# First layer's messages: the product formed with features on partitions, intermediates in PSUM, and edge-pair counts taken once per octet with lists for the boundaries

## The chip, the cores and the metric

One core of a Trainium2 chip runs the whole program in one launch. The metric is the device time of one execution in microseconds, from the first to the last instruction of the program with what lies around it, and the runs are given by their median. Engines are named as in the profile: PE is TensorE, PEld its weight loads, DVE is VectorE, ACT is ScalarE, POOL is GpSimd, SP is SyncE, which here issues loads.

## What is computed

Two graph layers over 12,500 nodes of 64 features and 212,500 edges, each followed by a layer norm. The change is in the first layer:

```python
Wxh = x @ Wl.T + bl                       # nodes, 64 features
h = silu(rbf @ Wf1.T + bf1)               # edges
f_ij = h @ Wf2.T + bf2                    # edges: the filters
msg = f_ij * Wxh[j]                       # edges: i = src, j = dst, edges ordered by dst
agg = segment_sum(msg, i)                 # back to nodes, by src
y = layernorm(x + agg) * gamma + beta
x = layernorm(x + y)
...                                       # second layer: weighted messages, MLP, layer norm
```

## The kernel before

The edges come ordered by `dst`. They are worked through in octets of T = 8 tiles of P = 128 edges, 1,024 edges; an octet is one step of the loop, and there are 208 of them, four to one turn of a hardware loop on each engine (S = 4 sets of row buffers). Nodes are counted in NB = 98 blocks of 128. Since edges are ordered by `dst`, the destination nodes of an octet lie within 128 successive rows.

`set_up` (from line 376) loads edges and node features, computes `Wxh` and writes it to memory as three bf16 parts (`part_rows`), and prepares per-edge constants on VectorE. `sorted_messages` (line 787) is the loop. For each octet:

- SyncE loads the edges' `rbf` rows (L824), a broadcast row of relative destinations (L827) and the 128 rows of `Wxh` parts (L831).
- TensorE, in the order of `steady`: `blocks` counts per source block with two products against a triangle and two against its complement (L908, L911), and adds the octet to a table of pairs (source block, destination block) in PSUM with eight products of two columns, at a column read into a register first (L914, L937); `nodes` picks each edge's `Wxh` row by a 0/1 window, eight tiles by three parts (L924), edges on partitions; `inputs` transposes the next octet's `rbf` (L896); `outputs` forms the filters, edges on partitions (L932); `hidden` is the next octet's first filter product, features on partitions (L903).
- ScalarE: the message's high bf16 part (L859), its middle part (L863), a small copy of the 0/1 sides for two octets ahead (L844), the copy `in_t` of the transposed inputs (L849) and `silu` (L854).
- VectorE, in the order of `steady`: the product of filters and picked rows into one of two `msg` buffers (L1023); the next octet's one-hot of source blocks (L968) and window (L974); the rest behind the high part (L1029); small steps on equal blocks (L980 to L985); the low part (L1033); the positions of the next octet's edges in their source block's region (L990 to L1011); and the next octet's filter bias `f_s` (L1016), which waits for `outputs` by semaphore `f2`.
- GpSimd issues eight indirect scatters (L1087) that write the octet's 1,024 rows of three parts into `region_rows`, one region a source block. It waits for the low part (`lw`) and the positions (`po`); ScalarE's high part of the same buffer, four octets on, waits for the scatters to land.

Each engine runs its list in its written order; between engines only semaphores order the work. Those that the prediction speaks of: `tr` (transposed inputs are there), `f2` (output products), `xw` (node products), `m` (product), `hw` (high part). `region_sums` (line 1107) then reads region by region and sums rows to nodes; beside it VectorE turns the table of pairs into lists for the second layer. The rest of the program (`node_update`, `split_x1`, `source_rows`, `run_sums`, `node_mlp`) is not touched. A general path (`messages` and others) is taken only if a flag says that the edges do not fit the sorted one.

Of the kernel before, what the change touches and what calls it, by code (L numbers as in the profile page):

```python
# [6 lines left out]
BF16 = mybir.dt.bfloat16  # L7
# [5 lines left out]
P = 128  # L13
# [32 lines left out]
def program(nc, n_nodes, n_edges, x, src, dst, dst_next, ew, rbf, w, out, wxh_rows, x1_rows, sorted_rows, q_block_row,  # L46
# [13 lines left out]
    with ctx:  # L60
# [85 lines left out]
        ind = edges_space[:, 2 * NT:3 * NT].bitcast(BF16).rearrange("p (n k) -> p n k", k=2)  # L146
# [50 lines left out]
        eps = sb("eps", [P, 1])  # L197
        wts = {k: sb(f"w_{k}", list(a.shape)) for k, a in w.items()}
# [6 lines left out]
        base_block = sb("base_block", [P, NGC * P], I32)  # L205
# [170 lines left out]
        def set_up():  # L376
# [3 lines left out]
            with nc.Block() as block:  # L380
# [100 lines left out]
                def _(e):  # L481
# [45 lines left out]
                    for g in range(GN):  # L527
# [16 lines left out]
                    step(e.tensor_scalar(base_block[:, 0:NG], base_i[:, 0:NG], 7, None, ALU.logical_shift_right))  # L544
                    step(e.tensor_copy(spread, base_block[:, 0:NG]))
                    step(e.tensor_tensor(grouped(below), grouped(hi_d[:, :]),
                                         spread.unsqueeze(2).broadcast_to([P, NG, T]), ALU.subtract))
                    step(e.tensor_scalar(ind[:, :, 0], below, 0.5, None, ALU.is_lt))
                    step(e.tensor_scalar(ind[:, :, 1], below, 0.5, None, ALU.is_ge))
# [9 lines left out]
                    step(e.memset(base[:, :], 0.0))  # L559
# [227 lines left out]
        def sorted_messages():  # L787

            own = stage_sems(0)
            found = carve(0, (S, T * RW // 2), (S, T * D), (2, T, D), (S, PARTS * D // 2), (2, T))  # L790
            rows_f = [a.rearrange("p (t w) -> p t w", t=T) for a in found[0:S]]
            rows_b = [a.bitcast(BF16).rearrange("p (t w) -> p t w", t=T) for a in found[0:S]]
            rbf_s, msg = found[S:2 * S], found[2 * S:2 * S + 2]
            near = [a.bitcast(BF16) for a in found[2 * S + 2:3 * S + 2]]
            sides = [a.bitcast(BF16).rearrange("p (t k) -> p t k", k=2) for a in found[3 * S + 2:3 * S + 4]]
            counts = ps_rank[:, 0:NB * TQ]
            left = rest[:, :].rearrange("p (t d) -> p t d", d=D)
# [3 lines left out]
            tr, ev, h1, si, f2, f1, xw, wi, oh, rk, c1, c2, c3, bs, ww, pr, pr2, po, m, hw, r1, mw, lw, me, ov, st, sd, ba = (  # L801
                own(f"f_{k}") for k in (
                    "tr", "ev", "h1", "si", "f2", "f1", "xw", "wi", "oh", "rk", "c1", "c2", "c3", "bs", "ww",
                    "pr", "pr2", "po", "m", "hw", "r1", "mw", "lw", "me", "ov", "st", "sd", "ba"))
# [9 lines left out]
            with nc.Block() as block:  # L814
# [24 lines left out]
                def _(e):  # L839
                    seed(e, ev, si, hw, mw, sd)  # L840
# [1155 lines left out]
```

## Time and profile before

| what | us |
|---|---|
| median of three timed runs | 4505.93 (4484.11 to 4534.75) |
| the profiled execution | 4534.11 |
| its span, first to last instruction | 4532.1 |
| the loop of `sorted_messages` in it, about | 150 to 3209 |
| `region_sums`, about | 3242 to 3525 |
| node update and the second layer | 3525 to 4532 |

The page gives for the whole span TensorE busy 53%, VectorE 62%, ScalarE 20%, GpSimd 51%; the mean granted TensorE clock was 0.668 of 2.4 GHz, where 0.5 is the lower of its two levels (1.2 GHz). A timeline row reads: start, duration, engine, line, operation, tile written and tiles read, and in brackets how long the engine was idle before it and what ended that wait ("remote": nothing whose record ended near the signal). TensorE's ends are modelled. An f32 product shows as two TensorE instructions in the trace and as one in the order of the program.

### The profile page before, as it was taken

The numbers are of one execution on the slowest core, as the hardware profiler recorded it, in microseconds if no ns is written. First come the engines' busy times: TensorE is split into PE (matmuls) and PEld (weight loads), VectorE is DVE, ScalarE is ACT, GpSimd is POOL, SyncE is SP. The second block draws the span as 40 slices with busy tenths as digits, with TensorE's granted clock in tenths as the row PEclk, the third lists the DMA queues.
The fourth block names the chain that finished last, engine by engine and source line by source line (L and its number), as shares of the span: only waits on it lengthen the run. The fifth ranks groups of instructions, "written<-read, shape, count | busy, mean of one in ns | idle before, by whom it ended". The sixth has DMA issues, their size and how long they took to land. (4 is left out here: it accounts for less than half of the span.)

```text
span 4532.1 us, 63572 instructions
## 1 busy us (share of the span) xinstructions
PE 2382.5 (53%) x20588; PEld 1905.7 (42%) x20589; DVE 2794.0 (62%) x5154; ACT 925.1 (20%) x1879; POOL 2299.4 (51%) x2228
## 2 busy tenths in 40 slices
PE   2454554455455555554455554554366056665775
PEld 2343333343334433443344333343366045555764
DVE  5555555555555555555555555555466899997776
ACT  2111111111111111111111111111111245551002
POOL 0455555555565555555555555555311655555552
PEclk9656666656666666666655656666689555557998
DMA  9322222222222222222222222222379079998993
GB/s 261 86 66 66 67 63 66 63 68 66 61 70 68 65 67 68 66 65 65 63 68 67 63 65 64 68 65 67 125 288 367 23 266 304 306 305 341 410 394 115
DMA packets 249377, 600.59 MB, mean 133 GB/s; under 512 B 100744, under 2 KB 117904, under 8 KB 236688
## 3 DMA queue, kind: packets, MB, share of 16 engines
q1 hardware_dynamic: 177488, 384.38, 27.3%
q0 software_dynamic: 68336, 213.37, 13.0%
q8 instruction: 89, 1.46, 0.1%
q10 hardware_dynamic: 3408, 0.92, 0.1%
q14 instruction: 56, 0.46, 0.0%
HBM read 399.44 MB, written 199.25 MB: 132 GB/s over the span
## 5 line engine op out<-in xcount | busy, mean ns | idle before, releaser
L1087 POOL DMA_INDIRECT region_rows<-x_space,pos x1664 | 1707.3, 1026 | 1387.8 <-DVE x_space L1033 884.5
L903 PE MATMUL ps_th<-in_t,w_wf 128*128 128x512 f32 x416 | 347.5, 931 | 1016.0 <-ACT in_t L849 774.8
L1016 DVE TENSOR_TENSOR f_s<-ps_fx,w_bf 128x512 f32<-128x512 f32 x208 | 143.3, 689 | 1035.9 <-remote 1013.8
L903 PEld LDWEIGHTS ps_th<-in_t,w_wf 128*128 128x128 f32 x416 | 95.9, 285 | 1068.7 <-ACT in_t L849 809.9
L849 ACT COPY in_t<-ps_th 128x512 f32<-128x512 f32 x208 | 122.0, 586 | 1735.2 <-remote 1528.3
L932 PE MATMUL ps_fx<-w_wf,hid_t 128*128 128x128 f32 x1664 | 385.0, 378 | 142.4 <-issue 140.8
L932 PEld LDWEIGHTS ps_fx<-w_wf,hid_t 128*128 128x128 f32 x1664 | 343.5, 290 | 147.8 <-issue 147.2
L914 PEld LDWEIGHTS ps_agg<-x_space,onehot 128*98 128x98 bf16 x1664 | 331.1, 274 | 37.2 <-issue 24.7
L1003 DVE TENSOR_REDUCE rank<-masked 128x8 f32<-128x784 f32 x208 | 327.1, 1572 | 21.4
L911 PE MATMUL ps_rank<-onehot,tri 128*128 128x392 bf16 x416 | 153.0, 462 | 302.7 <-DVE onehot L968 225.1
L914 PE MATMUL ps_agg<-x_space,onehot 128*98 128x2 bf16 x1664 | 298.9, 301 | 0.0
L924 PEld LDWEIGHTS ps_fx<-x_space,window 128*128 128x128 bf16 x4992 | 270.9, 127 | 2.9 <-issue 2.9
L924 PE MATMUL ps_fx<-x_space,window 128*128 128x64 bf16 x4992 | 265.8, 227 | 5.6 <-issue 5.6
L1440 POOL TENSOR_TENSOR agg<-x_space,agg 128x576 f32<-128x576 f32 x131 | 179.2, 1368 | 143.0 <-ACT agg L1420 143.0
L854 ACT ACTIVATE hid_t<-ps_th,w_bf 128x512 f32<-128x512 f32 x208 | 142.9, 687 | 466.2 <-PE ps_th L903 380.2
L1404 PE MATMUL ps_th<-tmp_space,x_space 128*128 128x64 bf16 x2646 | 143.1, 230 | 177.3 <-DVE x_space L1368 177.3
L896 PE MATMUL ps_th<-ident,x_space 128*128 128x128 f32 x832 | 207.2, 394 | 25.1 <-issue 15.1
L1029 DVE TENSOR_TENSOR rest<-x_space 128x512 f32<-128x512 f32 x208 | 143.7, 691 | 111.5 <-ACT x_space L859 111.0
L1404 PEld LDWEIGHTS ps_th<-tmp_space,x_space 128*128 128x128 bf16 x2646 | 128.6, 122 | 192.4 <-DVE x_space L1368 192.4
L999 DVE TENSOR_TENSOR masked<-onehot,base 128x784 f32<-128x784 bf16 x208 | 202.8, 975 | 7.2
L911 PEld LDWEIGHTS ps_rank<-onehot,tri 128*128 128x128 bf16 x416 | 36.9, 117 | 395.7 <-DVE onehot L968 272.2
L1368 DVE TENSOR_SCALAR x_space<-x_space,scalars 128x1152 bf16<-128x1152 bf16 x196 | 194.1, 991 | 6.7 <-DMA x_space<-key_rows 6.6
(243 smaller groups left out, 4705.7 us busy)
## 6 DMA issues: line engine op xcount, KB each, us to landing
tmp_space<-region_rows SPq DMA_DIRECT2D x98, 882.0 KB, 6.4
run_rows<-agg SPq DMA_DIRECT2D x98, 873.0 KB
x_space<-key_rows SPq DMA_DIRECT2D x98, 576.0 KB
x_space<-rbf SPq DMA_DIRECT2D x208, 256.0 KB
rel_bc<-rel_rows SPq DMA_DIRECT2D x208, 256.0 KB
region_rows<-x_space,pos POOLq DMA_INDIRECT x1664
region_rows<-x_space SPq DMA_DIRECT2D x1, 14259.0 KB, 73.0
x_space<-part_rows SPq DMA_DIRECT2D x208, 48.0 KB
```

What stands on the lines that cost most here:

```text
L896: last = e.transpose(ps_t[:, t * P:(t + 1) * P], rbf_s[j][:, t * P:(t + 1) * P], ident[:, :])
L903: e.matmul(ps_h[:, :], wts["wf1"][:, :], in_t[:, :], start=True, stop=True).then_inc(h1, 1)
L911: e.matmul(counts, tri[:, :], onehot_n(j % 2)[:, :, t:t + TQ], start=False, stop=(t + TQ == T))
L914: last = e.matmul(ps_pairs[0:NB, bass.ds(b, 2)], onehot_n(j % 2)[:, :, t], sides[j % 2][:, t, :], start=False, stop=False)
L924: last = e.matmul(ps_x[:, t * D:(t + 1) * D], window_t[:, j % 2, t * P:(t + 1) * P], near[j][:, c * D:(c + 1) * D], start=(c == 0), stop=( ...
L932: last = e.matmul(ps_f[:, t * P:(t + 1) * P], hid_t[:, t * P:(t + 1) * P], wts["wf2"][:, :], start=True, stop=True)
L999: e.tensor_tensor(masked_n, onehot_n(j % 2), base[:, :].unsqueeze(2).broadcast_to([P, NB, T]), ALU.mult).then_inc(ww, 1)
L1003: e.tensor_reduce(rank8[:, :], masked_n.rearrange("p n t -> p t n"), AX.X, ALU.add).then_inc(pr, 1)
L1087: e.indirect_dma_start(out=region_rows, out_offset=bass.IndirectOffsetOnAxis(ap=pos[j][:, t:t + 1], axis=0), in_=rows_f[j][:, t, :], in_of ...
L1368: e.tensor_scalar(which[n % 2], key_bc[b % KB][:, (n % 2) * U * P:(n % 2 + 1) * U * P], node_1, None, ALU.is_equal).then_inc(oh, 1)
L1404: last = e.matmul(ps_rows[n % 2][:, t, :], which[n % 2][:, t * P:(t + 1) * P], x1_parts[:, n // 2, c, :], start=(c == 0), stop=(c == PARTS ...
L1440: e.tensor_tensor(left[n % 3], msg[n % 2], rows_b[n // 2 % OB][:, half(n), 0:D], ALU.subtract).then_inc(r1, 1)
```

## The change

- **Features on partitions.** The node products swap their operands: three parts of `near` are the weights, and four tiles of the window stream as 512 columns into one half of the partitions; six products in place of 24. `outputs` becomes one product of 512 columns with `wf2` as weights. The filter bias moves from VectorE (`f_s`, L1016) to ScalarE, as a per-partition bias of an activation. VectorE's product is then 128 x 512 with features on partitions, in SBUF, and TensorE transposes it back (`back`, four transposes) into PSUM.
- **PSUM homes.** The message `msg` lives in PSUM (`ps_cnt`), single in place of double; the rest `left` too (`ps_agg[1]`); the running base of the counts is in `ps_rank`, behind the counts, so `blocks` waits until the positions have read it (`ww` in place of `bs`).
- **Pair counts.** Each octet is counted at its first destination block: two products of 392 columns in place of eight of two, with weights made on VectorE per octet (`block_of_octet`, 196 comparisons), and one product of eight columns that lists the source blocks of edges past the boundary (`moved`). The register load and the copies of `sides` go. `region_sums` turns the sums and the lists into the table (`pair_counts`, six VectorE steps and two products).
- **Set-up** makes `moved` and `octet_blocks` in place of `base_block` and `ind`.

```diff
@@ sorted_messages, ScalarE @@
-                    def which_side(i, j):
-                        e.wait_ge(rk, count_of(i, j, 2))
-                        e.copy(sides[j % 2], ind[:, tiles(i, j), :]).then_inc(sd, 1)
+                    def filters(i, j):
+                        e.wait_ge(m, count_of(i, j, 1))
+                        e.wait_ge(f2, count_of(i, j))
+                        e.activation(filters_t, ps_f[:, :], ACT.Identity, bias=wts["bf2_col"][:, 0:1]).then_inc(fe, 1)
                     def high_part(i, j):
                         e.wait_ge(sc[j], i * (16 * T) + 16 * T)
-                        e.wait_ge(m, count_of(i, j))
-                        e.copy(rows_b[j][:, :, 0:D], msg[j % 2]).then_inc(hw, 1)
+                        e.wait_ge(bk, count_of(i, j))
+                        e.copy(rows_b[j][:, :, 0:D], msg).then_inc(hw, 1)
                             parts(i, j)
-                            after(which_side, i, j, 2)
                             after(inputs, i, j, 2)
+                            after(filters, i, j)
                             after(hidden, i, j, 2)
@@ sorted_messages, TensorE @@
-                        e.wait_ge(bs, count_of(i, j, 1))
+                        e.wait_ge(ww, count_of(i, j, 1))
...
-                        e.wait_ge(sd, count_of(i, j))
-                        for t in range(T):
-                            last = e.matmul(ps_pairs[0:NB, bass.ds(b, 2)], onehot_n(j % 2)[:, :, t], sides[j % 2][:, t, :],
-                                            start=False, stop=False)
+                        e.wait_ge(ob, count_of(i, j))
+                        for t in range(0, T, TQ):
+                            e.matmul(ps_pairs[0:NB, 0:NB * TQ], block_of_octet[j % 2][:, 0, :], onehot_n(j % 2)[:, :, t:t + TQ],
+                                     start=False, stop=False)
+                        last = e.matmul(ps_pairs[0:NB, NB * TQ:PAIRS], block_of_octet[j % 2][:, 1, :], moved[:, tiles(i, j)],
+                                        start=False, stop=False)
...
-                        for t in range(T):
+                        for h in range(2):
                             for c in range(PARTS):
-                                last = e.matmul(ps_x[:, t * D:(t + 1) * D], window_t[:, j % 2, t * P:(t + 1) * P],
-                                                near[j][:, c * D:(c + 1) * D], start=(c == 0), stop=(c == PARTS - 1))
+                                last = e.matmul(ps_x[h * D:(h + 1) * D, :], near[j][:, c * D:(c + 1) * D],
+                                                window_half(j, h), start=(c == 0), stop=(c == PARTS - 1))
...
-                        e.wait_ge(f1, count_of(i, j, 1))
+                        e.wait_ge(fe, count_of(i, j, 1))
                         e.wait_ge(si, count_of(i, j))
+                        e.matmul(ps_f[:, :], wts["wf2"][:, :], hid_t[:, :], start=True, stop=True).then_inc(f2, 1)
+
+                    def back(i, j):
+                        e.wait_ge(hw, count_of(i, j, 1))
+                        e.wait_ge(r1, count_of(i, j, 1))
+                        e.wait_ge(m, count_of(i, j))
                         for t in range(T // 2):
-                            last = e.matmul(ps_f[:, t * P:(t + 1) * P], hid_t[:, t * P:(t + 1) * P],
-                                            wts["wf2"][:, :], start=True, stop=True)
-                        last.then_inc(f2, 1)
+                            last = e.transpose(ps_cnt[:, t * P:(t + 1) * P], product[:, t * P:(t + 1) * P], ident[:, :])
+                        last.then_inc(bk, 1)
@@ sorted_messages, VectorE @@
+                        e.tensor_tensor(block_of_octet[j % 2][:, :, :], iota[:, None, 0:NB].broadcast_to([P, 2, NB]),
+                                        octet_blocks[:, bass.ds(i * S + j, 1), :].rearrange("p g k -> p (g k)").unsqueeze(2)
+                                        .broadcast_to([P, 2, NB]), ALU.is_equal).then_inc(ob, 1)
-                    def filters(i, j):
-                        e.wait_ge(m, count_of(i, j, 1))
-                        e.wait_ge(f2, count_of(i, j))
-                        e.tensor_tensor(f_s[:, :, :], ps_f[:, :].rearrange("p (t d) -> p t d", d=D),
-                                        wts["bf2"][:, None, :].broadcast_to([P, T, D]), ALU.add).then_inc(f1, 1)
                     def products(i, j):
-                        e.wait_ge(hw, count_of(i, j, 2))
-                        e.wait_ge(f1, count_of(i, j))
+                        e.wait_ge(bk, count_of(i, j, 1))
+                        e.wait_ge(fe, count_of(i, j))
                         e.wait_ge(xw, count_of(i, j))
-                        e.tensor_tensor(msg[j % 2], ps_x[:, :].rearrange("p (t d) -> p t d", d=D), f_s[:, :, :],
-                                        ALU.mult).then_inc(m, 1)
+                        e.tensor_tensor(product, ps_x[:, :], filters_t, ALU.mult).then_inc(m, 1)
@@ region_sums, VectorE @@
+                    def pair_counts():
+                        step(e.tensor_reduce(by_octet, ps_pairs[0:NB, 0:NB * TQ].rearrange("p (n t) -> p n t", t=TQ), AX.X, ALU.add))
+                        step(e.tensor_scalar(late, ps_pairs[0:NB, NB * TQ:PAIRS], -1.0, None, ALU.add))
...
```

One octet's stretch of TensorE's list, in the loop, before. Names: `onehot` holds the source blocks, `ps_agg` the pair table, `ps_fx` the picked rows and the filters, `ps_th` the transposed inputs and the hidden values.

```order
L937 ISA
L937 TENSOR_LOAD base_block
L937 ISA x2
L908 MATMUL ps_rank<-onehot,not_tri 128x392 x2
L911 MATMUL ps_rank<-onehot,tri 128x392 x2
L914 ISA
L914 MATMUL ps_agg<-x_space,onehot 98x2 x8
L924 MATMUL ps_fx<-x_space,window 128x64 x24
L896 MATMUL ps_th<-ident,x_space 128x128 x4
L932 MATMUL ps_fx<-w_wf,hid_t 128x128 x4
L902 REGISTER_ALU
L903 MATMUL ps_th<-in_t,w_wf 128x512
```

The same stretch of TensorE's list now.

```order
L921 MATMUL ps_rank<-onehot,not_tri 128x392 x2
L924 MATMUL ps_rank<-onehot,tri 128x392 x2
L927 MATMUL ps_agg<-onehot,block_of_octet 98x392 x2
L929 ISA
L929 MATMUL ps_agg<-edges_space,block_of_octet 98x8
L939 MATMUL ps_fx<-window,x_space 64x512 x6
L909 MATMUL ps_th<-ident,x_space 128x128 x4
L946 MATMUL ps_fx<-hid_t,w_wf 128x512
L915 REGISTER_ALU
L916 MATMUL ps_th<-in_t,w_wf 128x512
L953 MATMUL ps_cnt<-ident,rest 128x128 x4
```

The many small products have become few wide ones, the register load is gone, and four transposes of the product (`rest` is its tile) stand at the end, behind the next octet's hidden product.

One octet of ScalarE's list, in the loop, before: the message's two parts, the copy of the sides, the inputs and the hidden values.

```order
L859 CAST x_space<-x_space 128x8x64
L863 CAST x_space<-rest 128x8x64
L844 ISA
L844 COPY x_space<-edges_space 128x16
L848 REGISTER_ALU
L849 COPY in_t<-ps_th 128x512
L854 ACTIVATE hid_t<-ps_th,w_bf 128x512
```

And now.

```order
L868 CAST x_space<-ps_cnt 128x8x64
L872 CAST x_space<-ps_agg 128x8x64
L852 REGISTER_ALU
L853 COPY in_t<-ps_th 128x512
L863 ACTIVATE f_s<-ps_fx,w_bf_col 128x512
L858 ACTIVATE hid_t<-ps_th,w_bf 128x512
```

The parts are read from PSUM, the copy of the sides is gone, and the filters (`f_s`) of the next octet stand between the inputs and the hidden values of the octet after it.

## Rows read from the trace of the kernel before

**Rows 1.** Stretch view, the loop; PE, PEld, DVE, ACT, POOL busy us.
```profile
core 0: us, PE busy (x) PEld busy (x) DVE busy (x) ACT busy (x) POOL busy (x), PEclk, DMA share, GB/s
150.00:3209.00 3059.00, 1573.75 (x10348) 1183.89 (x10345) 1671.83 (x3727) 531.60 (x1033) 1695.41 (x1652) 0.62 0.23 65
```

**Rows 2.** One line's view, VectorE's product L1023: durations in ns, first and last start.
```profile
L1023 DVE TENSOR_TENSOR x_space<-ps_fx,f_s x208: 691/692/693, 149.9 to 3208.6; 128x512 f32<-128x512 f32 x104
```

**Rows 3.** Waits in the loop: us in total, times, longest.
```profile
ACT in_t L849 <- remote: 1528.3, 105, 17.5
DVE f_s L1016 <- remote: 1013.8, 100, 12.0
POOL region_rows L1087 <- DVE x_space L1033: 884.5, 117, 24.9
```

**Rows 4.** Timeline, a long period: start, us, engine, line [idle before <-releaser].
```profile
1462.76 0.69 DVE L1023 TENSOR_TENSOR x_space<-ps_fx,f_s 128x512 f32<-128x512 f32 x1
...
1465.92 1.44 PE L924 MATMUL ps_fx<-x_space,window 128*128 128x64 bf16 x24
...
1467.17 1.09 PE L896 MATMUL ps_th<-ident,x_space 128*128 128x128 f32 x4
...
1468.06 1.91 PE L932 MATMUL ps_fx<-w_wf,hid_t 128*128 128x128 f32 x8
...
1469.47 0.98 POOL L1087 DMA_INDIRECT region_rows<-x_space,pos  x1 [0.30 <-issue]
...
1478.47 0.98 POOL L1087 DMA_INDIRECT region_rows<-x_space,pos  x1 [0.30 <-issue]
1479.23 0.59 ACT L849 COPY in_t<-ps_th 128x512 f32<-128x512 f32 x1 [13.52 <-remote]
...
1479.87 2.08 PE L903 MATMUL ps_th<-in_t,w_wf 128*128 128x512 f32 x2 [9.90 <-issue]
...
1481.48 0.69 DVE L1016 TENSOR_TENSOR f_s<-ps_fx,w_bf 128x512 f32<-128x512 f32 x1 [10.53 <-remote]
...
1482.27 0.69 DVE L1023 TENSOR_TENSOR x_space<-ps_fx,f_s 128x512 f32<-128x512 f32 x1
```

**Rows 5.** Timeline, the short period behind it.
```profile
1483.77 0.69 DVE L1029 TENSOR_TENSOR rest<-x_space 128x512 f32<-128x512 f32 x1
...
1486.66 1.00 POOL L1087 DMA_INDIRECT region_rows<-x_space,pos  x1 [7.21 <-DVE x_space L1033]
1486.68 1.10 PE L896 MATMUL ps_th<-ident,x_space 128*128 128x128 f32 x4
...
1487.81 0.59 ACT L849 COPY in_t<-ps_th 128x512 f32<-128x512 f32 x1 [2.59 <-PE ps_th L896]
...
1490.34 0.69 DVE L1016 TENSOR_TENSOR f_s<-ps_fx,w_bf 128x512 f32<-128x512 f32 x1
...
1491.11 0.69 DVE L1023 TENSOR_TENSOR x_space<-ps_fx,f_s 128x512 f32<-128x512 f32 x1
```

**Rows 6.** Timeline, GpSimd alone, first issues of two successive octets.
```profile
1516.72 0.99 POOL L1087 DMA_INDIRECT region_rows<-x_space,pos  x1 [8.92 <-DVE x_space L1033]
...
1527.89 0.98 POOL L1087 DMA_INDIRECT region_rows<-x_space,pos  x1 [0.30 <-issue]
```

**Rows 7.** Timeline, TensorE alone, at the lower clock.
```profile
1512.21 0.86 PE L908 MATMUL ps_rank<-onehot,not_tri 128*128 128x392 bf16 x2
1512.87 0.85 PE L911 MATMUL ps_rank<-onehot,tri 128*128 128x392 bf16 x2
```

**Rows 8.** Groups of the loop by line: count | busy us, mean ns | idle before.
```profile
L1029 DVE TENSOR_TENSOR rest<-x_space 128x512 f32<-128x512 f32 x207 | 143.0, 691 | 110.7 <-ACT x_space L859 110.1 <-issue 0.6
L1016 DVE TENSOR_TENSOR f_s<-ps_fx,w_bf 128x512 f32<-128x512 f32 x207 | 142.6, 689 | 1035.9 <-remote 1013.8 <-issue 22.1
...
L859 ACT CAST x_space<-x_space 128x512 bf16<-128x512 f32 x207 | 127.2, 614 | 164.3 <-DVE x_space L1023 159.9 <-issue 4.0
...
L968 DVE TENSOR_TENSOR onehot<-edges_space,block_iota 128x784 bf16<-128x784 bf16 x207 | 115.2, 556 | 0.0
```

More of the change, by code:

```diff
@@ L204, in program @@
         base_i = sb("base_i", [P, NGC * P], I32)
-        base_block = sb("base_block", [P, NGC * P], I32)
+        block_of_octet = [sb(f"block_of_octet{u}", [P, 2, NB], BF16) for u in range(2)]
         sorted_i, local_i, near_i = (sb(f"{k}_i", [P, 1], I32) for k in ("sorted", "local", "near"))
@@ L789, in sorted_messages @@
             own = stage_sems(0)
[L790 removed]
+            found = carve(0, (S, T * RW // 2), (S, T * D), (S, PARTS * D // 2))
             rows_f = [a.rearrange("p (t w) -> p t w", t=T) for a in found[0:S]]
             rows_b = [a.bitcast(BF16).rearrange("p (t w) -> p t w", t=T) for a in found[0:S]]
[L793 to L795 removed]
+            rbf_s = found[S:2 * S]
+            near = [a.bitcast(BF16) for a in found[2 * S:3 * S]]
             counts = ps_rank[:, 0:NB * TQ]
[L797 removed]
+            base_ps = ps_rank[:, NB * TQ:NB * (TQ + 1)]
+            filters_t, product = f_s[:, :, :].rearrange("p t d -> p (t d)"), rest[:, :]
+            window_half = lambda j, h: window_t[:, j % 2, :].rearrange("p (q h n) -> p h q n", h=2, n=P)[:, h, :, :]
+            msg, left = (a[:, 0:T * D].rearrange("p (t d) -> p t d", d=D) for a in (ps_cnt, ps_agg[1]))
             masked_n = masked[:, :, :].rearrange("p t n -> p (t n)").rearrange("p (n t) -> p n t", t=T)
@@ L944, in steady @@
                             after(hidden, i, j)
+                        back(i, j)
                     inputs(0, 0)
@@ L957, in _ @@
                     last.then_inc(f_all, 1)
-                    e.matmul(ps_pairs[0:NB, 0:NBP], zeros[:, 0:NB], zeros[:, 0:NBP], start=False, stop=True).then_inc(f_zero, 1)
+                    e.matmul(ps_pairs[0:NB, 0:PAIRS], zeros[:, 0:NB], empty, start=False, stop=True).then_inc(f_zero, 1)
                 @block.vector
@@ L1043, in steady @@
                         after(positions, i, j)
-                        after(filters, i, j)
                     block_onehot(0, 0)
@@ L1161, in _ @@
                     for b in range(NB):
+                        if b == COUNTS - 2:
+                            e.wait_ge(d_, n_pairs)
+                            e.matmul(ps_table[0:NB, 0:NB], by_octet, ident[0:NB, 0:NB], start=True, stop=False)
+                            e.matmul(ps_table[0:NB, 0:NB], late_counts, ident[0:NB, 1:NB + 1], start=False, stop=True).then_inc(pt, 1)
                         if b == STARTS - 2:
```

84 lines of the change are left out of this document (52 added, 32 removed).

## The prediction

> **What bounds the kernel now.** I read the stretch view first, to see which engine fills the loop of the first layer's messages. None does: of 3059 us VectorE is busy 1672, GpSimd 1695, TensorE 1574 and ScalarE 532 [rows 1]. So something waits. The product at line 1023 opens an octet's round on VectorE; its 208 starts run from 149.9 to 3208.6 us, 3058.7 / 207 = 14.78 us an octet [rows 2].
>
> The view of waits says where: VectorE sat 1013.8 us ahead of the filter add `f_s` in 100 waits, so about 10.1 us in every second octet, ScalarE 1528 us ahead of the copy `in_t`, and GpSimd 884.5 us for the finished rows [rows 3]. The first two are ended by "remote": no engine's record ends near enough to the signal to be named.
>
> The timeline shows two kinds of period. A long one takes 1482.27 - 1462.76 = 19.51 us [rows 4]. By the records TensorE has done the node products (L924), the transposes (L896) and the output products (L932) by 1469.97. Yet ScalarE's `in_t`, which needs those transposes, starts at 1479.23, and `f_s`, which needs L932, at 1481.48. GpSimd meanwhile issues scatter after scatter, the last ending at 1479.45. In the short period the same transposes end at 1487.78 and `in_t` starts at 1487.81; there GpSimd was idle for 7.21 us up to 1486.66, so through the node products as well [rows 5]. That period is 1491.11 - 1482.27 = 8.84 us [rows 4, 5]. So the bound is a signal of TensorE that arrives some 10 us late when its node products fall into GpSimd's issues. It is the signal and not the arithmetic: the hidden product L903, behind L932 in TensorE's order, had run 1.6 of its 2.08 us before `f_s` was let go.
>
> My reading is that TensorE's completions queue up: each matmul and each weight load must be reported, the node products put 48 reports into 1.44 us, and GpSimd's issues slow their way out. This is inferred from two timelines.
>
> **The change part by part.** TensorE: L908, L911, L914, L924, L896, L932 and L903 are 2+2+8+24+4+8+2 = 50 matmuls an octet (an f32 product counts twice). After it: blocks 4, pair counts 3, nodes 6, transposes 4, outputs 2, hidden 2, new transposes back 4, together 25. Reports are halved, and the node products send 12 in place of 48. They also stream more: at the lower clock two products of 392 columns come 0.66 us apart from the next two [rows 7], so 0.84 ns a column. Nodes become 6 x 512 columns, 2.58 us; pair counts 0.7; blocks 1.3; the two sets of transposes 1.1 each; outputs and hidden, both now 512 columns of f32 like L903, 2.08 each [rows 4]. The sum is 10.9 us an octet at 1.2 GHz, and about half of that at 2.4; the granted clock of the loop was 0.62 on the mean [rows 1].
>
> VectorE: it loses `f_s` (0.69 us and a hand-off, 0.77 in [rows 5]) and gains 196 block comparisons; 784 take 0.556 [rows 8], so 0 to 0.56, and I take 0.25. Sources in PSUM cost it nothing extra: L1016 reads PSUM in 689 ns, L1029 SBUF in 691 [rows 8]. The added wait: the message now returns through TensorE before ScalarE's high part. Product 0.72, transposes 1.1, high part 0.61 [rows 8], hand-offs 0.2: `rest` can start 2.65 us after the product's start, where it started after 1.50 [rows 4, 5]. VectorE has 0.25 of new work to fill in, so it idles 0.9. Its round becomes 8.84 - 0.77 + 0.25 + 0.9 = 9.2 us. Behind the waiting `rest` stand the low part and the positions, and GpSimd waits for both; but that is latency, taken up by four row buffers.
>
> ScalarE: the filters come (0.69, as on VectorE), the small copies of `sides` go. Its 532 us [rows 1] are 2.6 us an octet and become at most 3.3: hidden under VectorE's round. If that cover went, the 0.69 would stand between output products and product, on the chain.
>
> GpSimd: the same eight scatters. Two octets' first issues stand 1527.89 - 1516.72 = 11.17 us apart when nothing holds it [rows 6], while eight undisturbed issues, spaced (1478.47 - 1469.47) / 7 = 1.286, take 10.29 [rows 4]. This is what is late next.
>
> The sum, if the late signal goes: VectorE's 1013.8 us leave, 3059 - 1014 = 2045 or 9.8 us an octet, which is below GpSimd's pace; so GpSimd sets 208 x 11.17 = 2323. The loop gains 3059 - 2323 = 736. Set-up trades equal numbers of small VectorE steps, 0. The new pair-count steps in the region sums, six small ones, are bounded by 0 (hidden) and six of some 1 us; the longer latency of the last octet adds 2 to 3. I take 6 for all of it. The profiled execution ran 4534.1 us: 4534.1 - 736 + 6 = 3804. That execution is 28 us above the median of the timed runs, 4505.93; I forecast 3800. This case's own range: 10.29 an octet gives 4534 - 919 + 6 = 3621; 12.5, where the three near-equal engines keep missing each other, gives 4534 - 459 + 6 = 4081.
>
> **The rivals.** First, half the lateness survives, since half the reports do: 507 of the 1014 us stay. The loop is 3059 - 507 = 2552, the time 4534 - 507 + 6 = 4033. For it: the blocks' and new back transposes' reports still run under GpSimd's issues, and now in every octet. Against: the short period sends its 50 matmuls and nothing is late.
>
> Second, the lateness stays whole and keeps its alternation; then `f_s` and everything else was beside it and the time is 4530, no change. For it: the releaser is unnamed, so the cause could sit wholly in GpSimd's transfers.
>
> Third, slower: the lateness follows what TensorE streams, and the node products' columns go from 24 x 64 = 1536 to 6 x 512 = 3072. Place: between node products and the release of filters and product. Price: 10.1 us become 20.2 in each second octet, another 1014, so 4534 + 1014 = 5548. It decides against the change from the point where the lateness of the mean octet exceeds today's 1014 / 208 = 4.9 us. The same end comes if every octet is late as the long one is: 208 x 19.51 = 4058, and 5533. Against it stands the L903 row. The Trainium skill (Perfetto Trace Analysis, section "Tensor Engine Instruction") says that the end of a TensorE record is an estimate and that the signal's travel lies outside it; by that rule 1469.97 need not be when the products ended, and the array itself could have been slow, which is this rival. The trace speaks against it as far as L903's start can be trusted.
>
> That the sorted path would not be taken any more, and the general one run instead, I hold below 1 in 100.
>
> **How the numbers follow.** Lateness gone, GpSimd bound: 0.52. Half survives: 0.24. Alternation unchanged: 0.08. Slower: 0.16. About 1% (45 us) is what a measurement here can tell from no change. Faster: 0.52 + 0.24 and 0.02 of the unchanged case, 0.78; within 1%: 0.05; slower: 0.16 + 0.01 = 0.17. The range starts at the first case's lower end, 3630, and reaches to 4540, over the half-surviving and the unchanged case; outside are the slower case and a little below. Within the likeliest case it is 3620 to 4080.
>
> **What would show it.** Right: in the loop GpSimd waits little for finished rows and its scatters stand 10.3 to 11.2 us an octet; VectorE's filter wait is gone and no wait of over 5 us "remote" stands ahead of ScalarE's `in_t` or filters; the product's starts are 11 to 11.5 us apart; `rest` waits for ScalarE's high part some 0.9 us. Wrong: waits of about 10 us remain ahead of `in_t`, or of the product, in every second octet (second rival) or in every one (third); or TensorE is full at the lower clock and GpSimd still waits.

## The result, and the profile after

The changed kernel took 4295.7 us (median of 10 runs, 4282 to 4376) against 4517.3 us of the kernel before: a ratio of 0.952, 95% interval 0.949 to 0.955, so 4.8% faster. The ratio leaves out one execution in a slower state, the one of 4376 us. The forecast was 3800. Its profiled execution ran 4295.6 us with a span of 4293.4.

Stretch view of the loop after; columns as in [rows 1]:
```profile
150.00:2966.00 2816.00, 1393.68 (x5169) 663.38 (x5169) 1589.93 (x3729) 635.99 (x1034) 1638.87 (x1651) 0.72 0.25 71
```
One line's view, VectorE's product, now L1040 (answers to [rows 2]):
```profile
L1040 DVE TENSOR_TENSOR rest<-ps_fx,f_s x208: 691/692/693, 150.6 to 2965.7; 128x512 f32<-128x512 f32 x104
```
The loop is (2965.7 - 150.6) / 207 = 13.60 us an octet, was 14.78. It lost 3058.7 - 2815.1 = 243.6 us, which is the whole gain of the profiled execution. Ahead of it are 0.7 us more, behind it 1327.7 us against 1323.5.

View of waits in the loop after, total us, times, longest (answers to [rows 3]):
```profile
ACT in_t L853 <- remote: 960.3, 93, 17.4
POOL region_rows L1101 <- DVE x_space L1049: 700.5, 109, 25.0
...
DVE rest L1040 <- ACT f_s L863: 456.4, 72, 13.0
```
The late signals are still there: 960 us ahead of `in_t` in place of 1528, up to 17.4 us at a time, and GpSimd still waits 700 us for rows.

Timeline of the changed kernel, a long period of 978.31 - 956.58 = 21.7 us and, from 978.31, a short one of 9.6 (answers to [rows 4, 5]):
```profile
956.58 0.69 DVE L1040 TENSOR_TENSOR rest<-ps_fx,f_s 128x512 f32<-128x512 f32 x1 [0.48 <-issue]
...
958.49 0.59 ACT L868 CAST x_space<-ps_cnt 128x512 bf16<-128x512 f32 x1 [2.76 <-PE ps_cnt L953]
...
959.02 0.84 PE L939 MATMUL ps_fx<-window,x_space 128*64 128x512 bf16 x6
...
959.80 0.66 PE L909 MATMUL ps_th<-ident,x_space 128*128 128x128 f32 x4
...
964.16 0.70 SPq L839 DMA_DIRECT2D x_space<-part_rows  x1
...
972.04 0.57 DVE L1017 TENSOR_REDUCE run<-ps_rank 128x98 f32<-128x392 f32 x1 [10.69 <-issue]
...
973.05 0.98 POOL L1101 DMA_INDIRECT region_rows<-x_space,pos  x1 [0.30 <-issue]
...
977.04 0.59 ACT L853 COPY in_t<-ps_th 128x512 f32<-128x512 f32 x1 [16.55 <-remote]
...
978.31 0.69 DVE L1040 TENSOR_TENSOR rest<-ps_fx,f_s 128x512 f32<-128x512 f32 x1 [1.74 <-ACT f_s L863]
...
981.52 0.33 SPq L839 DMA_DIRECT2D x_space<-part_rows  x1
...
983.94 0.66 PE L909 MATMUL ps_th<-ident,x_space 128*128 128x128 f32 x4
...
984.36 0.98 POOL L1101 DMA_INDIRECT region_rows<-x_space,pos  x1 [10.32 <-DVE x_space L1049]
...
984.63 0.59 ACT L853 COPY in_t<-ps_th 128x512 f32<-128x512 f32 x1 [1.92 <-PE ps_th L909]
```
Read what each signal of TensorE releases. The transposes L909 are over by the records at 960.46; `in_t` starts at 977.04. The counts' signal reaches VectorE's L1017 at 972.04, though the products behind the blocks ran at 959.02. GpSimd scatters with no break but the usual 0.30 us between two issues until 974.03; that run began at 943.11 and holds 24 scatters, three octets' worth. Of the loop's 110 such runs 62 hold 16 scatters and 17 hold 24. In the short period GpSimd is idle for 10.32 us, and `in_t` follows its transposes by 0.03 us. SyncE shows the same: its issue of the node rows takes 0.70 us in the long period and 0.33 in the short one.

Groups of the changed kernel's loop by line, count | busy us, mean ns | idle before (answers to [rows 8]):
```profile
L1045 DVE TENSOR_TENSOR ps_agg<-ps_cnt,x_space 128x512 f32<-128x512 f32 x207 | 144.8, 700 | 355.9 <-ACT x_space L868 263.0 <-issue 92.9
L1040 DVE TENSOR_TENSOR rest<-ps_fx,f_s 128x512 f32<-128x512 f32 x208 | 143.8, 692 | 535.2 <-ACT f_s L863 456.4 <-issue 78.7
...
L1017 DVE TENSOR_REDUCE run<-ps_rank 128x98 f32<-128x392 f32 x207 | 115.3, 557 | 177.2 <-issue 177.0
```
The last of these, in the kernel before (idle time by what ended it, us, times):
```profile
L994 DVE TENSOR_REDUCE run<-ps_rank x208: 553/556/567, 144.8 to 3203.5; 128x98 f32<-128x392 f32 x104
its engine sat idle before it (us, times) until:
  issue: 63.8, 19
```
That is VectorE's ledger. Its idle time ahead of filters and product fell from 1035.9 [rows 8] to 535.2, 500.7 less. Ahead of the row parts' subtraction it rose from 110.7 [rows 8] to 355.9, 245.2 more: that one now waits for the transposes back. Ahead of the counts it rose from 63.8 to 177.0, 113.2 more. Its busy time fell by 1671.8 - 1589.9 = 81.9. Together -500.7 + 245.2 + 113.2 - 81.9 = -224 of the 244; the other 20 are in small waits.

### The profile page after: what moved, and what is told of

Its sections match the earlier page's. It is cut to its first block and busy times, and to the rows that moved or that the text cites. A ratio compares the mean times of both kernels' runs of the same rounds, so it can differ in the third digit from the quotient of the medians.

```text
span 4293.4 us, 52515 instructions
## 1 busy us (share of the span) xinstructions
PE 2205.5 (51%) x15392; PEld 1383.3 (32%) x15392; DVE 2713.5 (63%) x5160; ACT 1030.1 (24%) x1879; POOL 2230.6 (52%) x2228
## 5 line engine op out<-in xcount | busy, mean ns | idle before, releaser
L1040 DVE TENSOR_TENSOR rest<-ps_fx,f_s 128x512 f32<-128x512 f32 x208 | 143.8, 692 | 535.2 <-ACT f_s L863 456.4
L953 PE MATMUL ps_cnt<-ident,rest 128*128 128x128 f32 x832 | 197.7, 384 | 439.5 <-DVE rest L1040 267.6
L1045 DVE TENSOR_TENSOR ps_agg<-ps_cnt,x_space 128x512 f32<-128x512 f32 x208 | 145.5, 700 | 357.4 <-ACT x_space L868 264.6
L953 PEld LDWEIGHTS ps_cnt<-ident,rest 128*128 128x128 f32 x832 | 134.2, 194 | 666.4 <-issue 666.4
L939 PE MATMUL ps_fx<-window,x_space 128*64 128x512 bf16 x1248 | 236.2, 498 | 0.0
L1438 PE MATMUL ps_th<-tmp_space,x_space 128*128 128x64 bf16 x2646 | 144.8, 231 | 177.0 <-DVE x_space L1402 177.0
L1017 DVE TENSOR_REDUCE run<-ps_rank 128x98 f32<-128x392 f32 x208 | 115.8, 557 | 181.3 <-issue 177.0
L946 PE MATMUL ps_fx<-hid_t,w_wf 128*128 128x512 f32 x416 | 219.2, 609 | 0.0
L1022 DVE TENSOR_TENSOR masked<-onehot,ps_rank 128x784 f32<-128x784 bf16 x208 | 202.0, 971 | 7.1
L1534 DVE TENSOR_TENSOR x_space<-x_space,iota_rep 128x3328 bf16<-128x3328 bf16 x98 | 187.4, 1912 | 3.6 <-DVE x_space L1530 0.2
L1454 ACT CAST agg<-x_space 128x576 bf16<-128x576 f32 x196 | 131.8, 673 | 218.7 <-DVE x_space L1410 218.6
L1277 DVE TENSOR_TENSOR x_space<-edges_space,iota_rep 128x2304 bf16<-128x2304 bf16 x98 | 133.0, 1357 | 81.1 <-ACT edges_space L1173 80.9
```

The lines of the kernel that those rows point to most:

```text
L939: last = e.matmul(ps_x[h * D:(h + 1) * D, :], near[j][:, c * D:(c + 1) * D], window_half(j, h), start=(c == 0), stop=(c == PARTS - 1))
L946: e.matmul(ps_f[:, :], wts["wf2"][:, :], hid_t[:, :], start=True, stop=True).then_inc(f2, 1)
L953: last = e.transpose(ps_cnt[:, t * P:(t + 1) * P], product[:, t * P:(t + 1) * P], ident[:, :])
L1022: e.tensor_tensor(masked_n, onehot_n(j % 2), base_ps.unsqueeze(2).broadcast_to([P, NB, T]), ALU.mult).then_inc(ww, 1)
L1045: e.tensor_tensor(left, msg, rows_b[j][:, :, 0:D], ALU.subtract).then_inc(r1, 1)
L1438: last = e.matmul(ps_rows[n % 2][:, t, :], which[n % 2][:, t * P:(t + 1) * P], x1_parts[:, n // 2, c, :], start=(c == 0), stop=(c == PARTS ...
```

## The experiments

Every run has a recorded span. The kernel before ran in each call of runs; it took 4366 to 4372 us on the chips of the first and fourth call and 4515 to 4537 on the others, so times are set against the kernel before of their own call. The changed kernel itself ran only where the kernel before took 4517 and 4523. If it keeps its ratio of 0.952, it takes 4157 to 4163 us where the kernel before takes 4366 to 4372; this is an estimate that no run checked. So read e1 to e4 and e13 to e16 by their ratio, and not by their octets against its 13.60. Octet: (last - first start of the product) / 207. `in_t`: ScalarE's wait there for "remote" in the loop. A dash: none worth a row in that view, no interval from a single run, or (e8) not read.

| run | edit | before us | this us | ratio (95%) | octet us | `in_t` us |
|---|---|---|---|---|---|---|
| e1 | node products in 24 | 4372 | 4543 | - | 14.78 | 1478 |
| e2 | thin load | 4372 | 4231 | - | 13.25 | 911 |
| e3 | before, 8 node products | 4372 | 4165 | - | 12.98 | 1025 |
| e4 | GpSimd issues the load | 4372 | 4116 | 0.943 (0.939-0.947) | 12.73 | 689 |
| e5 | half the scatters | 4515 | 3569 | - | 9.03 | - |
| e6 | loads from ScalarE | 4515 | 4308 | 0.951 (0.944-0.958) | 13.70 | 912 |
| e7 | GpSimd yields twice | 4515 | 3982 | 0.881 (0.876-0.887) | 12.08 | 811 |
| e8 | e6 and e7 | 4515 | 3989 | 0.883 (0.877-0.888) | - | - |
| e9 | three plain pauses | 4537 | 4027 | - | 12.15 | - |
| e10 | e7, 24 node products | 4537 | 4085 | - | 12.54 | 1425 |
| e11 | before, one yield | 4537 | 4089 | 0.901 (0.897-0.905) | 12.60 | 1360 |
| e12 | one yield | 4537 | 3993 | 0.879 (0.876-0.882) | 12.12 | 858 |
| e13 | three pauses, 64 columns | 4366 | 4241 | 0.976 (0.967-0.985) | 13.24 | 887 |
| e14 | three pauses, 320 | 4366 | 4109 | 0.944 (0.936-0.952) | 12.65 | 843 |
| e15 | one pause, 832 | 4366 | 4090 | - | 12.54 | 845 |
| e16 | two pauses, 320 | 4366 | 4226 | - | 13.23 | 957 |
| e17 | two pauses, 832 | 4523 | 3954 | 0.875 (0.868-0.883) | 11.88 | 948 |
| e18 | the changed kernel again | 4523 | 4307 | 0.954 (0.946-0.961) | 13.73 | 955 |

**Count, load or scatters (e1 to e4).** The trace of after had added a suspect: the stalls began where SyncE issued the broadcast load of the relative numbers among GpSimd's scatters. e1 cuts the node products:
```
-                                last = e.matmul(ps_x[h * D:(h + 1) * D, :], near[j][:, c * D:(c + 1) * D],
-                                                window_half(j, h), start=(c == 0), stop=(c == PARTS - 1))
+                                last = e.matmul(ps_x[h * D:(h + 1) * D, q * P:(q + 1) * P], near[j][:, c * D:(c + 1) * D],
+                                                window_half(j, h)[:, q, :], start=(c == 0), stop=(c == PARTS - 1))
```


> The changed kernel, but the six node products of 512 columns are 24 of 128 columns again: the same columns, 18 more matmuls and weight loads per octet. Report theory (mine, on record: TensorE's completion reports queue up): lateness returns to what it was before the change or exceeds it, the loop goes from 13.6 us per octet back to 14.8 or more, 4550 us or more. Load theory (TensorE's and SyncE's signals are both held up when the broadcast load of the relative numbers is issued while GpSimd issues its scatters): the number of matmuls does not matter, 13.4 to 14.0 us per octet, 4260 to 4380 us. Scatter theory (GpSimd's scatters alone hold them up): the same as the load theory.

View of waits, e1's loop:
```profile
ACT in_t L853 <- remote: 1478.0, 103, 16.8
DVE rest L1041 <- ACT f_s L863: 1051.3, 100, 12.8
```
14.78 us an octet, and waits of the size of [rows 3]. With the same columns, 18 more matmuls and 18 more weight loads the changed kernel has the old lateness back; in this one run it is 4% slower than the kernel before of its call. So the number of TensorE's instructions counts, and the load theory's 13.4 to 14.0 was wrong.

e2 loads one row in place of 128 copies of it:
```
-e.dma_start(rel_bc[j % 2][:, :], q[bass.ds(i * S + j, 1), :].broadcast_to([P, T * P])).then_inc(rl[j], 16)
+e.dma_start(rel_bc[j % 2][0:1, :], q[bass.ds(i * S + j, 1), :]).then_inc(rl[j], 16)
```


> The changed kernel, but the load of the relative numbers in each octet brings one row of 2 KB to one partition instead of to all 128 (the other partitions keep the numbers of the first two octets, loaded once ahead of the loop: the node rows that the products use are left wrong; positions and scatters are as they were). Its place in SyncE's queue, its waits and its signal stay. Load theory: the 10-us waits for remote signals go, the products come 11.0 to 11.8 us apart at GpSimd's pace, 4296 - 208 x 2 to 2.6 = 3750 to 3900 us. Scatter theory and report theory: nothing changes, 4250 to 4340 us.

13.25 us an octet, 911 us of late signals and 4231 / 4372 = 0.968 of the kernel before, no better than the change itself: the load's data is not the cause.

e3 takes the kernel before with `near[j][:, 0:D]` alone in its node products:

> The kernel before the change, but with one of the three parts of the node rows in the node products, 8 matmuls instead of 24 per octet (the middle and low parts are left out of the sums). Report theory: 32 matmuls and weight loads fewer... that is 16 matmuls and 16 weight loads fewer per octet, so most of the lateness goes, periods of 19.5 us vanish, 11.2 to 12.5 us per octet, 3800 to 4060 us. Load theory and scatter theory: the two kinds of period remain (about 10 and 19.5 us), at most the 1 us of TensorE per octet goes, 4330 to 4530 us.

12.98 us, 207 us below the kernel before of its call. That is the 1 us an octet which the load theory allowed at most, so the time alone does not rule that theory out, and it is above the report theory's 11.2 to 12.5. VectorE's late wait for the output products fell to 443 us from 1013.8 on the first chip, and 1025 us stay ahead of `in_t`: fewer instructions seem to shorten the lateness, and they do not end it.

In e4 GpSimd's program calls the load ahead of each octet's scatters, and SyncE's does not:

> The changed kernel, but GpSimd issues the broadcast load of the relative numbers itself, ahead of the scatters of the octet two before, so that this load no longer falls among the scatters by SyncE's hand; all work is done. Load theory: the stall of SyncE and TensorE goes; GpSimd has one more issue of about 1 us per octet on its 10.3 us, so 11.3 to 12.5 us per octet, 3820 to 4070 us. If what matters is the broadcast's 128 reads meeting the scatters in the DMA queues, whoever issues it: as now or worse, 4250 to 4500 us. Report theory: 4296 us or somewhat more by GpSimd's added issue, up to 4500 us.

12.73 us is above the load theory's range, and the ratio of 0.943 is little better than the change's own 0.952. It made me look at GpSimd's own run of scatters, in which this load is a break of other work; that the break is what helped is not shown here.

**A backlog that passes when GpSimd stops (e5 to e8).** The new theory: completions of TensorE pass slowly while GpSimd issues scatters, and at once when it stops. e5 is `for t in range(0, T, 2)` around the scatter, with the waits on its signals halved:

> The changed kernel with four of the eight scatters of each octet left out (half of the message rows are not written; the regions are zeroed ahead of the loop, which adds some 100 us to the set-up, so the distance of the products is what counts and not the total). Backlog theory (new: while GpSimd issues scatters, TensorE's completions pass at some 0.4 to 0.7 us per matmul or weight load, and when it stops the whole backlog passes within a microsecond; a wait for TensorE thus lasts until GpSimd's run of scatters ends): the runs are half as long, so the waits are at most half as long and rarer, 9.6 to 11 us per octet instead of 13.6. Report theory (the number of reports alone): 13 to 14 us per octet, as the matmuls are the same. If GpSimd's own pace were the bound: it falls from 10.3 to 5.2 us per octet, and the loop to the undisturbed 9.5 us.

One line's view, e5's product:
```profile
L1045 DVE TENSOR_TENSOR rest<-ps_fx,f_s x208: 690/691/693, 365.7 to 2234.6; 128x512 f32<-128x512 f32 x104
```
View of ScalarE's waits, e5's loop:
```profile
ACT in_t L858 <- PE ps_th L914: 206.9, 183, 2.4
```
9.03 us an octet with the same 25 matmuls, and what ends `in_t`'s wait is again the record of the transposes, after 1.1 us on the mean. The time is below the 9.6 to 11 of the backlog theory and nearest to the 9.5 of the last rival, but the waits decide: no late signal is left, and in the changed kernel GpSimd's pace was not the bound, as it waited 700 us for rows. With runs of four scatters and a gap behind each there is no lateness.

e6 moves the three `dma_start` of an octet into ScalarE's program, behind the steps whose waits cover theirs:

> The changed kernel with all three loads of an octet (rbf, relative numbers, node rows) issued by ScalarE instead of SyncE, at points where their waits have long been met; SyncE does nothing in the loop. Load theory (SyncE's loads begin the stall): the stalls go, 11.2 to 12 us per octet, 3790 to 3960 us at the first chip's pace. Backlog theory: SyncE's instructions no longer take turns with TensorE's completions and the loads are no longer 5 us late, but the backlog stays as long as GpSimd scatters: 12.3 to 13.5 us per octet. Report theory: 13.6 us per octet, no change.

13.70 us: SyncE's loads are not the cause, and the backlog theory's 12.3 to 13.5 fell too, with its guess that SyncE takes turns with TensorE.

e7 lets GpSimd yield:
```
+                        e.wait_ge(f2, count_of(i, j) + 1)
                         e.sem_inc(s_go, 1)
                         for t in range(T):
+                            if t == T // 2 and not last:
+                                e.wait_ge(bk, count_of(i, j) + 1)
+                                e.sem_inc(s_go, 1)
```


> The changed kernel, but GpSimd waits, ahead of each octet's eight scatters, for TensorE's filter products of the next octet, and after four of them for its transposes back of the next octet: two pauses per octet in which the backlog can pass. Backlog theory: the waits of ScalarE for TensorE (960 us in the loop) shrink to less than 300 us while GpSimd waits more; its 10.3 us of scatters plus two pauses of 0.5 to 1.5 us make 11.5 to 13 us per octet. Report theory and load theory: the pauses only take time from GpSimd, 13.6 us per octet or more, up to 16.

12.08 us, 0.881 of the kernel before, where the change alone gave 0.952: waits added to a busy engine are worth more than the change. ScalarE's 811 us at `in_t` did not fall to 300; VectorE's wait for the filters fell to 177.0.

> Both of the last two edits: ScalarE issues the loads and GpSimd yields twice per octet. Backlog theory: the better of the two or below, 11.3 to 12.5 us per octet. Load theory: as with the loads on ScalarE alone plus the pauses, 11.5 to 13. Report theory: 13.6 or more.

3989 against 3982: the loads' place adds nothing here either.

**Is it the silence, or the order? (e9 to e12).** e9 waits for nobody:
```
                         for t in range(T):
+                            if t in (2, 4, 6):
+                                e.memset(tmp_space[:, 0:832], 0.0).then_inc(f_pause, 1)
```


> The changed kernel, but GpSimd clears a scratch tile of 832 columns (about 0.7 us) ahead of the third, fifth and seventh scatter of each octet: three pauses in its issues that wait for nobody. Backlog theory: GpSimd's not issuing is enough, the backlog passes in the pauses: GpSimd's 10.3 us plus 3 x 0.8 make 12.3 to 13.3 us per octet, against 13.6. If it were GpSimd's being busy at all, or the order that the waits of the yielding kernel set: 14.5 to 16 us per octet. Report theory: 13.6 or more.

Groups of e9's loop, GpSimd:
```profile
L1107 POOL DMA_INDIRECT region_rows<-x_space,pos x1637 | 1603.3, 979 | 438.3 <-issue 346.2 <-POOL tmp_space L1106 66.7 <-DVE x_space L1049 25.4
L1106 POOL MEMSET tmp_space<- 128x832 f32 x614 | 502.4, 818 | 0.0
```
View of ScalarE's waits, e9's loop:
```profile
ACT in_t L853 <- issue: 271.8, 142, 2.4
...
ACT in_t L853 <- PE ps_th L909: 122.3, 64, 3.0
```
The "remote" waits ahead of `in_t` are down to one of 2.9 us, and GpSimd's only wait for rows is the first, 25.4 us. GpSimd is never short of work: it is the bound, with its pauses counted, at 12.15 us where 12.3 to 13.3 was forecast. TensorE's burst still runs among scatters, four in a row:
```profile
1505.08 1.04 POOL L1107 DMA_INDIRECT region_rows<-x_space,pos  x1 [0.17 <-POOL tmp_space L1106]
...
1508.44 0.66 PE L909 MATMUL ps_th<-ident,x_space 128*128 128x128 f32 x4
...
1509.00 0.98 POOL L1107 DMA_INDIRECT region_rows<-x_space,pos  x1 [0.30 <-issue]
1509.13 0.58 ACT L853 COPY in_t<-ps_th 128x512 f32<-128x512 f32 x1 [1.32 <-issue]
```
`in_t` follows its transposes by 0.03 us. So pauses in the scatters are enough; TensorE need not be kept out of their way by the order of the work.

> The yielding kernel (two pauses of GpSimd per octet, 12.08 us per octet) with the node products cut into 24 of 128 columns again. Backlog theory: the reports are many only where they meet scatters; part of them still do, so the 18 added matmuls cost less than the 1.18 us they cost without the yields, 12.2 to 13.0 us per octet. Report theory: they cost 1.2 us as before or more, 13.3 to 14.8.

12.54 against 12.08: 18 more matmuls cost 0.46 us an octet where GpSimd yields; e1 had cost 14.78 - 13.60 = 1.18 without. Both differences are across chips and e1 and e10 ran once. By the ratios to the kernel before, e10 stands at 0.900 against e7's 0.881, and e1 at 1.039 against 0.952, which says the same more strongly.

e11 is the kernel before with the first of e7's two waits, e12 the changed kernel with the same:

> The kernel before the change with one edit: GpSimd waits, ahead of each octet's scatters, for the filter products of the next octet. Backlog theory: one pause per octet at the end of TensorE's burst lets the 50 reports pass, the alternation of 10 and 19.5 us goes, 11.5 to 13.5 us per octet instead of 14.78, 3840 to 4260 us. Report theory: 50 reports per octet are as many as before, 14.5 to 16 us per octet.

> The changed kernel with only the first of the two pauses: GpSimd waits ahead of each octet's scatters for the filter products of the next octet, and not in the middle for the transposes back. Backlog theory: ScalarE's wait for the filters and inputs ends as with two pauses, but the transposes back, which the changed kernel added between the product and the row parts, are late by what is left of the scatters: 12.3 to 13.5 us per octet, between the two. Report theory: 13.6 or more.

One wait takes the kernel before to 0.901, below the 0.952 of the whole change: most of what 50 matmuls an octet cost, they cost by meeting the scatters. Its 12.60 us are 0.48 above e12's, so some cost stays. In the changed kernel it gives 12.12, as much as two waits; the later pause was not needed.

**How long a silence (e13 to e18).** The same pauses, shorter or fewer:

> Three pauses per octet, each a clear of 64 columns instead of 832 (0.1 to 0.2 us instead of 0.82). If a break in the row of scatters is enough: GpSimd's 10.3 us plus 3 x 0.2 to 0.4, 11.0 to 11.6 us per octet. If the backlog needs time (its 50 reports at the rates seen in the gaps, about 0.5 us): the late waits come back, 12.5 to 13.6 us per octet.

> Three pauses per octet of 320 columns (about 0.35 us). If a break is enough: GpSimd's pace, 11.3 to 11.9 us per octet. If the backlog needs half a microsecond: partly late, 11.8 to 13 us per octet.

> One pause per octet of 832 columns (0.82 us), ahead of the fifth scatter. If the backlog forms again in each run of four scatters: waits of up to 5 us remain, 11.5 to 13 us per octet with alternating periods. If one pause per octet is enough: GpSimd's pace, 11.1 to 11.4.

> Two pauses per octet of 320 columns (about 0.35 us), ahead of the fourth and the seventh scatter. If short breaks are enough: 11.0 to 11.6 us per octet. If not: 12 to 13.6 us with alternating periods.

Timeline of GpSimd, a pause in e13:
```profile
1502.22 0.98 POOL L1107 DMA_INDIRECT region_rows<-x_space,pos  x1 [0.30 <-issue]
1503.18 0.19 POOL L1106 MEMSET tmp_space<- 128x64 f32 x1
1503.53 0.98 POOL L1107 DMA_INDIRECT region_rows<-x_space,pos  x1 [0.16 <-POOL tmp_space L1106]
```
The same in e9:
```profile
1503.14 0.97 POOL L1107 DMA_INDIRECT region_rows<-x_space,pos  x1 [0.30 <-issue]
...
1504.10 0.82 POOL L1106 MEMSET tmp_space<- 128x832 f32 x1
...
1505.08 1.04 POOL L1107 DMA_INDIRECT region_rows<-x_space,pos  x1 [0.17 <-POOL tmp_space L1106]
```
Between two scatters lie 1503.53 - 1503.20 = 0.33 us in e13, hardly more than the usual 0.30, and 1505.08 - 1504.11 = 0.97 in e9. e13 thus hid its pause. By the ratios e13 (0.976) and e16 (4226 / 4366 = 0.968) gain no more than the change itself (0.952), and e14 (0.944) and e15 (4090 / 4366 = 0.937) little more; that these two took part of the lateness is likely, but not shown, as the changed kernel did not run on that chip. Three silences of 0.97 us took all of the lateness in e9's one run.

> Two pauses per octet of 832 columns (0.82 us each), ahead of the first and the fifth scatter, so that no more than four scatters stand in a row. If the backlog passes in each: GpSimd's 10.3 us plus 2 x 0.62 make 11.4 to 11.8 us per octet, 3850 to 3930 us, the waits for remote signals gone. If not: alternating periods and 12 to 13 us per octet, 3980 to 4180 us.

> The changed kernel unedited. Every theory: 4296 us and a ratio of 0.952 to the kernel before, if this chip is like the first; if the kernel before takes about 4370 us here, the ratio shows whether the change gains as much on such a chip (0.95) or less (0.96 to 0.99).

e17 is the fastest that does all the work: 3954 us, 0.875 of the kernel before and 3953.95 / 4306.6 = 0.918 of the changed kernel on the same chip. It missed its forecast, 11.4 to 11.8 us with the remote waits gone, by little in time and wholly in the waits: `in_t` still has 160 remote waits, 947.5 us in all and up to 10.4 us each, though no run is longer than four scatters. But GpSimd waits only some 63 us for rows in place of 700, so e17 runs at GpSimd's pace as e9 does, with one pause less, and VectorE waits only 84.8 us for the filters.

## Why the prediction was wrong

- **The reading of the bound was right.** TensorE's signals, not its arithmetic, held the loop, and they are late under GpSimd's issues (e5, e9).
- **The step that failed** is "the sum, if the late signal goes": halving the reports was to remove VectorE's 1014 us and leave GpSimd's pace, -736 us. The measured loop lost 244, as 535 us of that wait survive and two new late waits come in. I had made the number of reports the cause and GpSimd's issues the brake. The runs show that both count (e1 and e10, e5 and e9), and that halving the first does not take the second away. I had compared 48 reports with 12, and gave the brake no length: I took eight scatters, 10.3 us, where the run in the long period above is 24 scatters, 943.11 to 974.03. Nor is the signal there at once when it ends: `in_t` came 3.0 us after the last scatter.
- **How the two combine is not shown.** In that long period 7 matmuls and 7 weight loads (the blocks) lie between the signals that came at 958.49 and 972.04, 13.55 us, and the next 10 and 10 took 5.00. One queue that drains evenly would pass one in 0.97 us and then one in 0.25. In the kernel before, in the long period of [rows 4], 10 matmuls and 10 weight loads (L911 and L914) ran from 1463.98 on, and they had been signalled when VectorE's counts began without a wait:
```profile
1464.61 1.44 PE L914 MATMUL ps_agg<-x_space,onehot 128*98 128x2 bf16 x8
...
1466.38 0.56 DVE L994 TENSOR_REDUCE run<-ps_rank 128x98 f32<-128x392 f32 x1
```
The next 28 and 28 took from there to `in_t` at 1479.23, 12.85 us or 0.23 each. No one rate fits, so a count of instructions alone does not say how late a signal will be.
- **The second miss: the change adds two late signals.** The transposes back stand between product and row parts: I gave `rest` 0.9 us of idling an octet, measured 355.9 / 207 = 1.72; in e9, where no signal is late, it is (139.9 + 8.4) / 207 = 0.72, so the 0.9 was right for transposes on time. The counts' signal, which I gave nothing, costs 113 us more than it did. Those 358 us are most of what the filters' wait gave back, 501.
- **The first rival was nearest.** It let half of the wait survive: 535.2 of 1035.9 did. Its 4033 us lacked the two new late signals. That half of the reports left half of the wait may be luck, as no one rate fits. The third rival fell: the node products stream twice the columns and the kernel is faster, and e1 streams the same columns as the changed kernel and is slower, so the lateness does not follow the columns; the second fell with the 4.8%. The measured time lies inside the whole range, 3630 to 4540, which ran from the likeliest case over the first rival to no change, but above the likeliest case's 3620 to 4080.
- **Most small terms held.** Set-up 0.7 us, forecast 0. Behind the loop 4.2 us, forecast 6. ScalarE 635.99 / 207 = 3.07 us an octet, under 3.3. The block comparisons took 0.36 us, inside 0 to 0.56, where I took 0.25. GpSimd's pace became the bound only once it paused (e9).
- **What stays open** is the path on which the completions wait, and whether GpSimd's issuing or the transfers that it starts is the brake. More traffic on the mean is not it: e9's loop moved 79 GB/s and e5's 85 (400 to 2230 us) with no late signal, the changed kernel's 71. SyncE's issue slows down in the long period above (0.70 us for 0.33; its records of that issue run from 3 to 1400 ns over the whole trace); VectorE's and ScalarE's instructions do not, the product took 691 to 693 ns in all 208 octets. The Trainium skill (NOTIFIC — the notification-queue block, section "Overflow: three behaviours, one of which stalls the engine") says that the unit which writes trace records holds its producers back rather than lose a record inside. By that rule the recording itself could be the brake; the trace agrees in so far as TensorE's signals and SyncE's issues slow together. Every run here was recorded, so none shows whether the lateness exists without it.

## What to carry to other kernels

When one engine waits for another whose work is long done, ask what a third was doing in that time, and how long it does so without a break, before paying for fewer signals. Test a suspected brake by letting go of it: one wait added to GpSimd took the kernel before to 0.901, the change, which halves TensorE's instructions, to 0.952. A change that adds a hand-off through the engine whose signals are late pays that lateness again.

## What the hardware showed unexpectedly

- While GpSimd issued 24 scatters back to back, `in_t` started 16.58 us after the record of its transposes ended, and SyncE's issue of the node rows took 0.70 us for 0.33; with silences of 0.97 us between scatters, three in eight, the lateness was gone (e9), with two in eight it was not (e17).
- The six node products take much less than the 2.58 us that I gave them at the lower clock: 497 ns each on the mean, but 234.7 / 207 = 1.13 us together at a mean granted clock of 0.72. In the long period above they start at 959.02 and the transposes behind them at 959.80, 0.78 us for 3072 columns or 0.25 ns a column, where L921 to L924, 957.88 to 958.23, took 0.45 ns a column. So they run partly side by side. Groups of the changed kernel's loop:
```profile
L939 PE MATMUL ps_fx<-window,x_space 128*64 128x512 bf16 x1242 | 234.7, 497 | 0.0
```
- GpSimd's clears stop VectorE's small copy: 170 ns (median) in the changed kernel, 1131 in e9 (one line's view of each, min/median/max in ns). The Trainium skill (SBUF — State Buffer, section "Who interferes with whom") says that a copy of VectorE can need the ports that it shares with GpSimd, and that one of the two then stands still for the other; the trace agrees in so far as the copy grows by 961 ns, somewhat more than the 818 ns of a clear. A pause without a clear was not tried apart from the yields.
```profile
L1006 DVE COPY x_space<-edges_space x208: 161/170/380, 141.1 to 2960.0; 128x16 f32 x102, 128x16 f32<-128x16 f32 x2
```
In e9:
```profile
L1006 DVE COPY x_space<-edges_space x208: 167/1131/1536, 142.8 to 2662.1; 128x16 f32 x102, 128x16 f32<-128x16 f32 x2
```
- Chips differ: the kernel before took 4366 and 4372 us on two of them and 4515 to 4537 on the others.
